# Expert slots packed into 48 tiles, walked as tile-expert pairs, with transposed inputs kept and result gathers split by expert order

**Profile.** One profiled execution on the slowest core, in us unless ns is written; L12 is line 12 of the kernel. 1 busy time (PEld: TensorE's weight loads), 2 busy tenths in 40 slices (PEclk: granted clock), 3 DMA queues, 4 the chain that ended last, 5 costly groups with the idle time before them and its releaser, 6 DMA issues.

```text
span 262.8 us, 4666 instructions
## 1 busy us (share of the span) xinstructions
PE 230.0 (88%) x1552; PEld 201.1 (77%) x1553; DVE 133.0 (51%) x396; ACT 130.6 (50%) x250; POOL 124.5 (47%) x140
## 2 busy tenths in 40 slices
PE   0579899967999979999999999999888888889864
PEld 0368678946999979999999999999755766767662
DVE  1964898120599633444433334654414445566562
ACT  1153025243666686666666666667114534455633
POOL 3000000057777746665566656603777777776000
PEclk9997999995899999999999999999999999999987
DMA  6989999924498856666665689995653333434011
GB/s 207 403 332 332 401 402 397 330 54 123 118 315 256 197 145 193 188 180 180 173 178 179 181 143 145 124 149 194 212 163 100 104 107 109 119 109 116 20 40 60
DMA packets 27935, 49.13 MB, mean 187 GB/s; under 512 B 4528, under 2 KB 18864, under 8 KB 27792
## 3 DMA queue, kind: packets, MB, share of 16 engines
q1 hardware_dynamic: 21824, 30.98, 33.0%
q0 software_dynamic: 6096, 17.95, 30.7%
HBM read 34.11 MB, written 14.81 MB: 186 GB/s over the span
## 4 chain that ended last, share of the span: by engine, by line
PE 47%; POOL 18%; DVE 13%; DMA 11%; issue 8%; ACT 1%; ACTq 1%; SPq 0%; POOLq 0%; DVEq 0%
PE ps L430 24%; POOL W L298 13%; PE ps L439 11%; PE ps L420 6%; DMA xf_rows<-scores 5%; POOL xT_area L298 3%; DMA y_rows<-y_area 2%; DVE cond_sel L698 2%; POOL rows_area L298 1%; DMA cond_w<-in_cond 1%; PE ps L517 1%; PE ps L337 1%; POOL xg_area L275 1%; DMA W<-y_rows,fetch 1%; DMA xg_area<-xf_rows,slot_token 1%
## 5 line engine op out<-in xcount | busy, mean ns | idle before, releaser
L275 POOL DMA_INDIRECT xg_area<-xf_rows,slot_token x79 | 75.9, 961 | 89.4 <-DMA xf_rows<-scores 49.6
L430 PE MATMUL ps<-xgT_area,wt_area 128*128 128x128 f32 x632 | 79.1, 279 | 1.6 <-ACT wt_area L585 1.6
L430 PEld LDWEIGHTS ps<-xgT_area,wt_area 128*128 128x128 f32 x632 | 75.8, 196 | 1.9 <-ACT wt_area L585 1.8
L838 DVE TENSOR_TENSOR h<-sg,ps 128x256 f32<-128x256 f32 (+1 forms) x40 | 16.7, 416 | 63.6 <-ACT sg L601 62.8
L585 ACT COPY wt_area<-W 128x512 f32 x79 | 45.1, 621 | 0.1
L597 ACT COPY xgT_area<-ps 128x512 f32<-128x512 f32 (+1 forms) x40 | 23.2, 580 | 36.3 <-PE ps L420 36.3
L439 PE MATMUL ps<-W,h 128*128 x158 | 40.7, 380 | 0.0
L298 POOL DMA_INDIRECT W<-y_rows,fetch x36 | 35.0, 972 | 11.0 <-issue 11.0
L846 DVE TENSOR_SCALAR y_area<-ps,xg_area 128x256 f32<-128x256 f32 x79 | 34.5, 478 | 5.2 <-PE ps L439 1.7
L439 PEld LDWEIGHTS ps<-W,h 128*128 128x128 f32 x158 | 27.0, 191 | 2.3 <-issue 0.3
L420 PE MATMUL ps<-cst,xg_area 128*128 128x128 f32 x158 | 24.8, 281 | 4.3 <-DMA xg_area<-xf_rows,slot_token 4.3
(11 more groups left out here) (148 smaller groups left out, 274.3 us busy)
## 6 DMA issues: line engine op xcount, KB each, us to landing
W<-in_experts SPq DMA_DIRECT2D x8, 1536.0 KB, 15.0
y_rows<-y_area SPq DMA_DIRECT2D x40, 256.0 KB, 2.9
y_rows<-zeros SPq DMA_DIRECT2D x1, 2048.0 KB, 21.5
xg_area<-xf_rows,slot_token POOLq DMA_INDIRECT x79, 3.5
X<-in_x SPq DMA_DIRECT2D x1, 1024.0 KB, 6.0
xf_rows<-rows_area SPq DMA_DIRECT2D x1, 1024.0 KB, 5.5
out<-X SPq DMA_DIRECT2D x8, 128.0 KB
W<-in_experts SPq DMA_DIRECT2D x1, 768.0 KB, 7.1
```

The source lines that it names most:

```text
L275: nc.gpsimd.indirect_dma_start(xg[:, s % UNROLL, t, :], None, xf_dram, bass.IndirectOffsetOnAxis(slot_token[:, 2 * s + t:2 * s + t + 1], 0 ...
L430: mm = T.matmul(halfbank(2 + u % 2)[:, t, c * P:(c + 1) * P], w_now[:, u % 2, t, at:at + INTER], xgT[:, u % 2, t, k, :], start=(k == 0), s ...
L838: V.tensor_tensor(h[:, u % 2, 0:n, :], sg[:, u % 2, 0:n, :], halfbank(2 + u % 2)[:, 0:n, INTER:], ALU.mult).then_inc(h_ready, 1)
```

**Old kernel.**

- time, median of 3 runs: 267.47 us (264.29 to 268.19)
- profiled execution: 264.6 us, span 262.8 us, mean granted clock 0.972
- TensorE matmul busy: 230.0 us (88%)
- TensorE weight load busy: 201.1 us (77%)
- VectorE, ScalarE, GpSimd busy: 133.0, 130.6, 124.5 us
- chain that ended last, by engine: TensorE 47%, GpSimd 18%, VectorE 13%, DMA 11%, issue 8%

**Computes.**

```python
# layer 0, after x0 = cond(x); T = 1024 tokens, E = 32, INTER = 128, TOPK = 6
scores = sigmoid(x0 @ gate_w.T)
# the best 4 of 8 groups by their highest score, then the best 6 experts in them
w = take(scores, idx); w = w / sum(w) * 2.5
g = einsum('td,eid->tei', x0, w11); u = einsum('td,eid->tei', x0, w33)
y = einsum('tei,te,edi->td', silu(g) * u, c, w22)
shared = silu(x0 @ sw1.T) * (x0 @ sw3.T) @ sw2.T
x = x + y + shared
# layer 1, after h0 = cond(x)
h = hbitlinear(h0, w_up, 8)        # fwht, 8-bit activations, ternary weights
x = x + hbitlinear(square(relu(h)), w_down, 8)
```

**Patch.** The slots of consecutive experts now follow each other without padding, so they fill exactly 48 tiles. A tile that holds slots of several experts is computed once with each of them: the loop goes over tile-expert pairs, at most 48 + 31 = 79, still two a step in 40 steps, written out in full where before it was a hardware loop in part. Each of the 48 tiles is gathered and transposed once; the transposes stay in a ring of 34 tiles in SBUF, and the gate and up products read them at a position held in a register. Three table rows (expert, ring position, weight column) are looked up in place of one. The gate weights of a gathered tile are copied aside (`keep_w`) so that the gather buffers, 4 steps deep in place of 8, come free. Results are stored by pair. The result gathers go by nearest expert: for the first three of a token's six experts in order, gathers may start before the loop has ended, 20 of them into ring places that are free by then, and the row numbers for them are worked out in the loop's second step (`fetches`). The store of the gate weights moves from the sync queue to ScalarE's. The spare rows of the result tensor are filled by a DRAM-to-DRAM copy (4 MB) in place of a store of zeros (2 MB). The handling of layer 1's weights moves from the loop's first steps to those behind step 24. The result buffers are 3 deep in place of 4.

```diff
-TILES_MAX = N * TOPK // P + E - 1
-TILES = -(-TILES_MAX // 8) * 8
+XTILES = N * TOPK // P
+XSTEPS = XTILES // 2
+PAIRS_MAX = XTILES + E - 1
+PAIRS = -(-PAIRS_MAX // 16) * 16
 UNROLL = 8
-YR = 4
-YG_EARLY = 2
+XR = 4
+LOOKUP = 8
+YR = 3
+XKEEP = 34
+SPARE = 14
 ROW = D + E
-STEPS = TILES // 2
+STEPS = PAIRS // 2
 ROUNDS = STEPS // UNROLL
-LAST_TILES = TILES_MAX - 2 * (STEPS - 1)
-HOT = 4
+LAST_PAIRS = PAIRS_MAX - 2 * (STEPS - 1)
+EARLY = 3
+AHEAD = XKEEP - SPARE
...
+            n = k * NT + i if k < EARLY else EARLY * NT + i * (TOPK - EARLY) + k - EARLY
+            if n < AHEAD:
+                return xgT_area[:, (SPARE + n) * D:(SPARE + n + 1) * D]
+            return wflat[:, YG_AT + (n - AHEAD) * D:YG_AT + (n - AHEAD + 1) * D]
...
-            sp.wait_ge(zeroed, 1)
-            sp.dma_start(y_dram.rearrange("(c p) d -> p c d", p=P)[:, TILES - 2 * UNROLL:, :],
-                         zeros[:, :].unsqueeze(1).broadcast_to([P, 2 * UNROLL, D])).then_inc(blank, 16)
-            sp.wait_ge(cw_ready, 1)
-            sp.dma_start(xf_tiles[:, :, D:ROW], scores[:, :, :]).then_inc(cw_out, 16)
+            blank_rows = y_dram[2 * XSTEPS * P:, :]
+            sp.dma_start(blank_rows, experts.rearrange("e p (c d) -> (e p c) d", d=D)[0:(PAIRS - 2 * XSTEPS) * P, :]).then_inc(blank, 16)
...
+            for s in range(STEPS):
+                n = pairs_in(s)
+                sp.wait_ge(y_copied, s + 1)
+                if s == XSTEPS:
+                    sp.wait_ge(blank, 16)
+                sp.dma_start(y_rows[:, s, 0:n, :], yv[:, s % YR, 0:n * D].rearrange("p (t d) -> p t d", t=n)).then_inc(y_out[s % YR], 16)
+                if s == XSTEPS:
+
+                    sp.wait_ge(w_col_ready, XSTEPS)
...
             pool.wait_ge(slots_ready, 1)
-            for s in range(STEPS):
-                if s >= UNROLL:
-
-                    pool.wait_ge(y_copied, s + 1 - UNROLL)
+            for s in range(XSTEPS):
+                if s >= XR:
+
+                    pool.wait_ge(w_col_ready, s + 1 - XR)
                 gather(s)
 
+            def fetch_rows(i, k):
+
+                nc.gpsimd.indirect_dma_start(yg(i, k), None, y_dram,
+                                             bass.IndirectOffsetOnAxis(fetch[:, i, TOPK - 1 - k:TOPK - k], 0)).then_inc(yg_in[i][k], 16)
+
+            pool.wait_ge(fetch_ready, 1)
             pool.wait_ge(mark_ready, 1)
-            stored = [pool.value_load(mark[0:1, u:u + 1], min_val=16, max_val=16 * STEPS // YR) for u in range(YR)]
-            pool.wait_ge(fetch_ready, 1)
             for u in range(YR):
-                pool.wait_ge(y_out[u], stored[u])
-            pool.wait_ge(tern_ready, 1)
+                pool.wait_ge(y_out[u], 16 * XSTEPS // YR)
+            for k in range(EARLY):
+                stored = [pool.value_load(mark[0:1, k, u:u + 1], min_val=16, max_val=16 * -(-STEPS // YR)) for u in range(YR)]
+                for i in range(NT):
+                    n = k * NT + i
+
+                    if n < AHEAD:
+                        pool.wait_ge(gu_ready, (SPARE + n + E) // 2)
+                    elif n == AHEAD:
+                        pool.wait_ge(y_copied, STEPS)
+                    if i == 0:
+                        for u in range(YR):
+                            pool.wait_ge(y_out[u], stored[u])
+                    fetch_rows(i, k)
...
+                for k in range(EARLY, TOPK):
+                    fetch_rows(i, k)
...
+            def gate_up(s, xs):
+                pe.wait_ge(w_now_ready, s + 1)
+                pe.wait_ge(xgT_ready, min(s + 1, XSTEPS))
+                for t in range(pairs_in(s)):
                     for c in range(2):
                         for k in range(KD):
                             at = k * 256 + c * INTER
-                            mm = T.matmul(halfbank(2 + u % 2)[:, t, c * P:(c + 1) * P], w_now[:, u % 2, t, at:at + INTER],
-                                          xgT[:, u % 2, t, k, :], start=(k == 0), stop=(k == KD - 1))
+                            mm = T.matmul(halfbank(2 + s % 2)[:, t, c * P:(c + 1) * P], w_now[:, s % 2, t, at:at + INTER],
+                                          xgT[:, bass.ds(xs[t], 1), k, :], start=(k == 0), stop=(k == KD - 1))
...
+            for s0 in range(0, STEPS, LOOKUP):
+                es = looked_up(mybir.EngineType.PE, 0, s0, s0 + LOOKUP, E - 1)
+                xs = looked_up(mybir.EngineType.PE, 1, s0 + 1, min(s0 + 1 + LOOKUP, STEPS), XKEEP - 1)
+                for u in range(LOOKUP):
+                    s = s0 + u
+                    if s + 2 < XSTEPS:
+                        turn_in(s + 2)
+                    if s + 1 < STEPS:
+                        gate_up(s + 1, xs[2 * u:])
+                    down(s, es[2 * u:])
+                    if s == 2:
+                        latest()
+                    if s == 4:
+                        latest_row()
+                    if s == XSTEPS + 6:
+                        pe.wait_ge(w_abs_ready, 1)
...
+                if i == 4:
+                    act.wait_ge(cw_ready, 1)
+                    A.dma_start(xf_tiles[:, :, D:ROW], scores[:, :, :]).then_inc(cw_out, 16)
...
+            def copy_in(s):
+                act.wait_ge(xa_psum, s + 1)
+                at = 2 * s % XKEEP
+                if 2 * s == XKEEP - 2 * NT:
+
+                    act.wait_ge(cond_ready, NPAIR + NPAIR)
+                if 2 * s >= XKEEP:
+
+                    act.wait_ge(gu_ready, (2 * s - XKEEP + E + 2) // 2)
+                A.copy(xgT_area[:, at * D:(at + 2) * D], ps[:, s % 2, :]).then_inc(xgT_ready, 1)
...
+                    if s == XSTEPS + 8:
+                        act.wait_ge(w_inv_ready, 1)
+                        for n in range(2):
+                            ins = A.activation(w_t[:, n, :], w_t[:, n, :], ACT.Identity, bias=magic[:, :], scale=w_inv[:, n:n + 1])
+                        ins.then_inc(w_t_ready, 1)
...
+            def fetches():
+
+                v.wait_ge(hot_used, NT)
+                link(V.tensor_tensor(place[:, :, :], place[:, :, :], chosen[:, :, :], ALU.mult))
+                link(V.tensor_scalar(shift[:, :], shift[:, :], float(P), None, ALU.mult))
+                link(V.tensor_tensor(srep[:, :, :], chosen[:, :, :], bc(shift[:, :], [1], [P, NT, E]), ALU.mult))
+                link(V.tensor_tensor(place[:, :, :], place[:, :, :], srep[:, :, :], ALU.add))
+                for i in range(NT):
+                    ins = V.max(place8[:, i, :], place[:, i, :])
+                link(ins)
                 V.tensor_scalar(fetch[:, :, :], place8[:, :, :], 1.0, None, ALU.subtract).then_inc(fetch_ready, 1)
+                link(tile_below(turn8[:, :, :], turn8[:, :, :], place8[:, :, :]))
+                V.tensor_reduce(latest_tile[:, :], turn8[:, :, :].rearrange("p i k -> p k i"), AX.X, ALU.max).then_inc(latest_ready, 1)
...
+            def keep_w(s):
+
+                v.wait_ge(xa_psum, s + 1)
+                V.tensor_copy(w_col[:, 2 * s:2 * s + 2, :], xg[:, s % XR, :, D:ROW]).then_inc(w_col_ready, 1)
...
+            def copy_y(s, at):
+                v.wait_ge(y_psum, s + 1)
+                v.wait_ge(w_col_ready, min(s + 1, XSTEPS))
+                if s >= YR:
+                    v.wait_ge(y_out[s % YR], 16 * (s // YR))
+                for t in range(pairs_in(s)):
+                    ins = V.tensor_scalar(yv[:, s % YR, t * D:(t + 1) * D], halfbank(6 + s % 2)[:, t, :],
+                                          w_cols[:, bass.ds(at[t], 1)], None, ALU.mult)
                 ins.then_inc(y_copied, 1)
 
-            def round_(s0, first=False, last=False):
-                es = experts_of(mybir.EngineType.DVE, s0, UNROLL)
-                for u in range(UNROLL):
-                    if not last or u + 1 < UNROLL:
-                        mul(s0, u + 1, tiles_in(u + 1, last))
-                    copy_y(es, s0, u, tiles_in(u, last), first)
-                    if first and u < NPAIR:
-                        condition1(u)
-                    elif first and u == NPAIR:
+            keep_w(0)
+            keep_w(1)
+            mul(0)
+            for s0 in range(0, STEPS, LOOKUP):
+                at = looked_up(mybir.EngineType.DVE, 2, s0, s0 + LOOKUP, XTILES * E - 1)
+                for u in range(LOOKUP):
+                    s = s0 + u
+                    if s + 2 < XSTEPS:
+                        keep_w(s + 2)
+                    if s + 1 < STEPS:
+                        mul(s + 1)
+                    copy_y(s, at[2 * u:])
+                    if s < NPAIR:
+                        condition1(s)
+                    if s == 1:
+                        fetches()
+                    if s == 3:
+                        latest()
+                    if s == 5:
+                        marks()
+                    if s == XSTEPS + 4:
                         weight_sums()
-
-            mul(0, 0)
-            round_(0, first=True)
-            weight_scales()
-            with v.Fori(1, ROUNDS - 1) as it:
```

(149 more changed lines are left out.)

223 lines of the change are left out of this document (104 added, 119 removed).

**Effect.** New time over old: 1.123, so slower.

The changed kernel took 297.96 us (median of 4 runs, 297.42 to 298.29), the kernel before on the same chip 265.88 us: ratio 1.123, 95% interval 1.115 to 1.131, so it is 12% slower. The profiled execution's span is 295.7 us where it was 262.8 us, 32.9 us more.

A forecast was written before the change was run, and what follows sets the result against it. TensorE was to bound the expert loop, result gathers the tail until the first sums, then TensorE. Start -4, transposes -6.7, index stall +3, tail +3.5: about -4 us on 267.5, so 264 us, range 256 to 275.

The forecast's parts named there:

- TensorE's sequencer might need 0.3 us more in each of 40 steps: Loop: strongest way to slower; gate and up products' moving operand addressed from a register, 12 us on top, ending near 276 us.
- The store of the gate weights, issued earlier on another queue: Start: gathers of x wait for this store; the loop starts about 4 us sooner, limited by the shared expert on TensorE.
- Only transposes vanish: Loop: steps stay 40; transposes of 31 tiles, or 15.5 steps at 0.43 us, go away, saving 6.7 us.
- VectorE gets index work into its full first steps: Loop, first steps: added index work on VectorE costs 3 us of stall; layer 1's weight scaling only moves.
- The tail loses 3.5 us: After the loop: first sums about 12 us after the last copy, not 3; then 6.7 us a token tile, not 7.5.

**Why the prediction was wrong.**

The forecast was a kernel about 1% faster, at 264 us; it is 12% slower. The main cause is a cost that the sum had no term for. The transposed inputs are kept in a ring of 34 tiles in SBUF, and at five places in the loop TensorE's sequencer now loads 16 ring positions (14 at the last) into registers, from an address 8 bytes off the 16-byte grid, and that load takes 3.8 to 4.8 us where one on the grid takes 1.1. With the ring positions moved by 14 elements and all else kept, the kernel went from 298.0 to 278.8 us. With such an off-grid load added to the kernel before, and no other change, that went from 265.7 to 281.1 us.

Point by point:

- **TensorE's sequencer might need 0.3 us more in each of 40 steps, 12 us, for addresses from registers.** This was the forecast's way to slower, and it named the right unit and the wrong work. The addresses from registers cost nothing that can be seen: a step's gate and up products take 1.79 us with them as without. What costs is to get the values into the registers. Such loads were in the trace before, one of 1.1 us at each of five places, and TensorE's didn't show as time because it had products queued; one of ScalarE's, of 1.51 us, did stand in the chain. The forecast has no word on their number or price, and so didn't ask how much of the queue was used up when a second one came. It could have feared 1.1 us more a place; that an address makes it 4 could not be read from the rows before.
- **No term for what a gap costs beyond itself.** After four of the five gaps, of 2.2 to 3.7 us, TensorE was at 1.2 GHz for a while: the products of the next step took 3.1 to 3.6 us in place of 1.79. After the third, of 2.8 us, they took 1.80. The five waits are 15.5 us; the kernel without the slow loads is 19.2 us faster.
- **The store of the gate weights, issued earlier on another queue, lets the loop start 4 us sooner.** It started 5.9 us later. The store was issued no earlier, at 42.5 us in place of 41.1, and landed 17.0 us after its issue in place of 12.7, because its 128-byte packets took turns with 64 KB packets of the new DRAM-to-DRAM fill of the spare result rows. The step that failed: the wait was read as a matter of the queue's order, and the new fill, named nowhere in the sum, was not asked for. With the store ahead of the fill the loop started 5.1 us sooner, and the fill then slowed the first gathers.
- **Only transposes vanish, 6.7 us.** Right. Steps without transposes are 2.65 us apart and those with them 3.09.
- **VectorE gets index work into its full first steps, 3 us of stall.** Right in kind, too small: three steps took 6.0 us more, one of them 7.5 us, 3.6 us of it in TensorE's wait for the index tile, because two tiny products that depend on it stand in TensorE's queue, in order with the large ones.
- **No term for the ring of transposed inputs.** From step 15 of the loop on, counted from 0, ScalarE waits for ring space before it copies the next weights, and so starts that copy only when the step before is done; six steps of 3.9 us in place of 3.09 are 5 us. With ScalarE's copy ahead of that wait five of them took 3.1 to 3.2 us, and all six with the other three costs gone as well.
- **The tail loses 3.5 us: first sums 12 us after the last copy, then 6.7 us a token tile.** Right in kind: they are complete 11 us after it, and the token tiles then follow at 6.5 us each. The loss is 1 us.

With four small edits that take away the slow loads, the ring wait, the store's delay and the index work's early place, and that leave the change's design as it is, the kernel took 264.4 us, ratio 0.993 (0.986 to 1.000) to the kernel before. That the forecast named this number is luck in good part, since its terms don't come out in that kernel either: by the profiled executions its loop starts 0.2 us later than in the kernel before and not 4 us sooner, the loop is 1.1 us shorter and not 3.7, and the rest is 1.6 us longer and not 3.5.

**What to carry to other kernels.**

Look for register loads in a loop even where no gap stands behind them: they take time in an engine's sequencer, and it is free only as long as the engine has that much work queued, and it has less where the sequencer itself had to wait just before. Lay tables from which registers are loaded so that each load begins on a multiple of 16 bytes (here 8 bytes off cost TensorE some 3 us a load), and look at the loads' own durations in the trace, not only at the engine's busy time. When a small transfer gets a queue of its own, ask what large packets the other queues send at that time; and on an engine that works in order, put no small product that waits for another engine between large ones, nor a wait for space ahead of a copy that doesn't need it.

**What the runs showed of the hardware.**

- A load of registers from SBUF by TensorE's sequencer costs by the register and by where it begins: 0.59 us for 8 and 1.1 us for 16 on the 16-byte grid (up to 1.7 us for 16 in single cases), 1.9 to 2.4 us for 8 and 3.8 to 4.9 us for 16 when it begins 8 bytes off. Two registers took 0.72 us 8 bytes off and 0.73 on the grid. It was slow off the grid in five kernels, before or behind the other load, and in a hardware loop as in a written-out one. Offsets of 4 and 12 bytes were not tried, nor loads off the grid of 8 or more registers on other engines. The Trainium skill gives a floor of about 600 ns for such a load in "DMA: Bandwidth & Descriptors", section "Latency and other measured facts". The load of 8 on the grid is near it, but shorter ones lie below: ScalarE's of 4 registers took 0.51 us and GpSimd's of one register 0.28 to 0.49 us.
- TensorE's array kept going for 2.4 to 2.9 us after its sequencer had begun such a pair of loads (103.7 to 106.2 us in one case), and with on-grid pairs of 2.2 to 3.1 us only 1.4 us of waiting was left in the five places together. In the kernel with all four edits one pair of 2.7 us left a wait of 2.0 us, as only 0.8 us of products was queued when it began.
- A wait of TensorE of 2.2 to 3.7 us was followed by a stretch at half the granted clock in four cases of five in the changed kernel, and not by one in the fifth, of 2.8 us.
- A queue with packets of 128 bytes beside one with packets of 64 KB got about one packet for each of the other's: 61 to 64 in 9.5 us. The first gathers beside that fill landed in 8.8 us in place of 2.9.
